# Recommendation tower on one core: a tenth table looked up on TensorE in three of eight blocks, second parts of tables made from copies in PSUM, and features packed 27 to a sample

### What does this kernel compute?

```python
e = jnp.stack([tbl_0[ids[:, 0]], ..., tbl_25[ids[:, 25]]], axis=1)          # (2048, 26, 128)
combined = jnp.concatenate((dense_features[:, None, :], e), axis=1)         # (2048, 27, 128)
interactions = jnp.einsum('bfd,bgd->bfg', combined, combined)
iu, ju = jnp.triu_indices(27, k=1)
z = jnp.concatenate((dense_features, interactions[:, iu, ju]), axis=1)      # 128 + 351
h = jnp.concatenate([z, dense_features], axis=1)                            # 607
h = jnp.maximum(h @ W_top1 + b_top1, 0.0)                                   # 512
h = jnp.maximum(h @ W_top2 + b_top2, 0.0)                                   # 256
y = h @ W_top3
```

### Which lines change?

- Table 20 (1250 rows) becomes a tenth small table. It is looked up in blocks 3, 5 and 7, and gathered in the others, so that six of the 274 gathers and their transposes go and three lookups of ten 125-row parts come (3 x 20 matmuls, 3 x 10 one-hot operations of VectorE).
- The second parts of the first nine tables were one subtraction each, with both inputs in SBUF. Now ScalarE first copies the raw table in pieces of at most 512 columns to a PSUM bank (20 copies, three banks in turn), and VectorE subtracts piece by piece with that copy as one input. The tenth is subtracted straight from SBUF.
- A pair of samples took 32 + 27 numbers in `feats`, with zeros between; now each takes 27, and the zeros between are not written.
- To make room, `diag` is one buffer, not two; `dense` has three buffers, not four; a raw table lies in `w2_sb` at first, and the tenth in `w2_sb` and `h2`, so `w2` and `w_pairs` are loaded later.
- In the tail the second layer of tile 14 stands between the two halves of the last products, no longer behind them.

```diff
-SMALL = (10, 13, 17, 19, 21, 23, 24, 25, 22)
+SMALL = (10, 13, 17, 19, 21, 23, 24, 25, 22, 20)
+LARGE = OTHERS[:15] + SMALL[9:] + OTHERS[15:] + SMALL[8:9]
+TENTH_IN = (3, 5, 7)
-LOOK_AT = ((0,), (1,), (2,), (3,), (4, NS), (5,), (6,), (7,))
+LOOK_AT = ((0,), (1,), (2,), (3,), (4, NINTH), (5,), (6, TENTH), (7,))
-TWO = W + SLOTS
-TWOS = P // 2
-FT = TWOS * TWO + 8
+FT = P * SLOTS + 8
+PIECES = tuple((k, a, min(a + BANK, CH[k] * D)) for k in (1, 3, 5, 7, 0, 2, 4, 6, NINTH) for a in range(0, CH[k] * D, BANK))
+STAGES = 3
-DENSE = 4
+DENSE = 3
 def gathers_of(t, k):
-    return CHUNK[k][1] - (k == NC - 1 and t >= JT)
+    return CHUNK[k][1] - (k == NC - 1 and t >= JT) - (k == NC - 2 and t // JT in TENTH_IN)
...
 # SyncE
+            sp.wait_ge(first_ids_ready, 1)
+            sp.wait_ge(look_full, NS - 1)
+            sp.wait_ge(lo_made, PIECES_OF[NS - 2][-1] + 1)
+            load_table(TENTH)
+                    if t == 0 and s == 1:
+                        sp.wait_ge(lo_made, PIECES_OF[NINTH][-1] + 1)
+                        sp.dma_start(w1_sb[0:PR, 0:PC * H1]..., w_pairs...).then_inc(w_in, 16)
+                    if t == 0 and s == 2:
+                        sp.wait_ge(tenth_lo_made, 1)
+                        sp.dma_start(w2_sb..., w2...).then_inc(w2_in, 16)
...
 # ScalarE
+            def stage(j):
+                if j >= STAGES:
+                    act.wait_ge(lo_made, j - STAGES + 1)
+                elif j:
+                    act.wait_ge(first_wanted_ready, 4 + 2 * j)
+                k, a, b = PIECES[j]
+                nc.scalar.activation(stage_bank(j), raw_table(k)[0][0][:, a:b], ACT.Copy).then_inc(raw_staged, 1)
...
+            finish_second_layer(LAST - 1)
             read_products(LAST, 1)
-            finish_second_layer(LAST - 1)
...
 # VectorE
+            def piece_of_second_part(j):
+                k, a, b = PIECES[j]
+                dve.wait_ge(hi_ready[k], 1)
+                dve.wait_ge(raw_staged, j + 1)
+                nc.vector.tensor_tensor(part_of(table_lo, k, a, b), stage_bank(j),
+                                        part_of(table_hi, k, a, b).bitcast(F32), ALU.subtract).then_inc(lo_made, 1)
             def second_part(k):
-                dve.wait_ge(hi_ready[k], 1)
-                nc.vector.tensor_tensor(part_of(table_lo, k), raw_table(k), part_of(table_hi, k).bitcast(F32),
-                                        ALU.subtract).then_inc(lo_ready[k], 1)
+                for j in PIECES_OF[k]:
+                    piece_of_second_part(j)
...
             second_part(0)
             one_hot(NS)
             second_part(2)
-            one_hot(NS + 1)
             second_part(4)
             second_part(6)
-            second_part(NS)
+            one_hot(NS + 1)
...
 # TensorE
             products(LAST, 0)
+            second_layer(LAST - 1)
             products(LAST, 1)
-            second_layer(LAST - 1)
```

More of the change, by code:

```diff
@@ L21 @@
 N_TABLES = 26
-SMALL = (10, 13, 17, 19, 21, 23, 24, 25, 22)
-SMALL_ROWS = (1000,) * 7 + (1250,) * 2
-LARGE = tuple(f for f in range(N_TABLES) if f not in SMALL) + SMALL[-1:]
+SMALL = (10, 13, 17, 19, 21, 23, 24, 25, 22, 20)
+SMALL_ROWS = (1000,) * 7 + (1250,) * 3
+OTHERS = tuple(f for f in range(N_TABLES) if f not in SMALL)
+LARGE = OTHERS[:15] + SMALL[9:] + OTHERS[15:] + SMALL[8:9]
+TENTH_IN = (3, 5, 7)
 CP = 125
@@ L30 @@
 NT, NG = len(SMALL), len(LARGE)
-NS = NT - 1
+NS = NT - 2
+NINTH, TENTH = NS, NS + 1
 SLOTS = 1 + NS + NG
 ORDER = (0,) + tuple(1 + f for f in SMALL[:NS]) + tuple(1 + f for f in LARGE)
-LOOK_AT = ((0,), (1,), (2,), (3,), (4, NS), (5,), (6,), (7,))
+LOOK_AT = ((0,), (1,), (2,), (3,), (4, NINTH), (5,), (6, TENTH), (7,))
 def tables_of(b):
-    return tuple(k for ks in LOOK_AT for k in ks if k < NS or b > 0)
+    return tuple(k for ks in LOOK_AT for k in ks if k < NS or k == NINTH and b > 0 or k == TENTH and b in TENTH_IN)
 LOOKS = tuple((b, k) for b in range(BLOCKS) for k in tables_of(b))
@@ L83 @@
 WHOLE_FIRST = (0, 2, 4, 6)
+PIECES = tuple((k, a, min(a + BANK, CH[k] * D)) for k in (1, 3, 5, 7, 0, 2, 4, 6, NINTH) for a in range(0, CH[k] * D, BANK))
+PIECES_OF = tuple(tuple(j for j, piece in enumerate(PIECES) if piece[0] == k) for k in range(NT))
+STAGES = 3
 TURN_AFTER = {2: 0, 3: 1, 5: 2, 6: 3, 7: 4}
 WANTED = 4
-DENSE = 4
+DENSE = 3
 def lookups_at(t, s):
@@ L94, in lookups_at, with slot_of @@
     return [LOOK_NO[b, k] for k in LOOK_AT[SEGS * (t % JT) + s] if (b, k) in LOOK_NO]
+def slot_of(k):
+    return 1 + (k if k < NS else NS + LARGE.index(SMALL[k]))
 def gathers_of(t, k):
-    return CHUNK[k][1] - (k == NC - 1 and t >= JT)
+    return CHUNK[k][1] - (k == NC - 1 and t >= JT) - (k == NC - 2 and t // JT in TENTH_IN)
 SIDES = 3
@@ L155, in tower_program @@
         picks = sb("picks", [NS, NS], F32R)
-        diag = [sb(f"diag{i}", [P, GROUPS * SLOTS]) for i in range(2)]
+        diag = sb("diag", [P, GROUPS * SLOTS])
         table = sb("table", [P, W * XW])
@@ L189, in tower_program @@
         w_in = sem("w_in")
+        w2_in = sem("w2_in")
         w1_ready = sem("w1_ready")
@@ L198, in tower_program @@
         hi_ready = [sem(f"hi_ready{i}") for i in range(NT)]
-        lo_ready = [sem(f"lo_ready{i}") for i in range(NT)]
+        raw_staged = sem("raw_staged")
+        lo_made = sem("lo_made")
+        tenth_lo_made = sem("tenth_lo_made")
         onehot_ready = sem("onehot_ready")
@@ L221, in tower_program @@
         tail_h2_ready = [sem(f"tail_h2_ready{i}") for i in range(2)]
-        def samples_at(at, some):
-            return bass.AP(tensor=feats[:, :].tensor, offset=at, ap=[[FEAT_TILES * FT, P]] + some + [[TWO, TWOS], [W, 2]])
         def slots_of(t, w, m):
-            return samples_at(t % FEAT_TILES * FT + w, [[1, m]])
+            at = t % FEAT_TILES * FT
+            return feats[:, at:at + P * SLOTS].rearrange("d (b w) -> d w b", w=SLOTS)[:, w:w + m, :]
         def slot_of_pair(v):
-            k = LOOKS[v][1]
-            return samples_at(LOOKS[v][0] % 2 * JT * FT + (1 + k if k < NS else SLOTS - 1), [[FT, JT]])
+            b, k = LOOKS[v]
+            at = b % 2 * JT * FT
+            return feats[:, at:at + JT * FT].rearrange("d (j x) -> d j x", j=JT)[:, :, 0:P * SLOTS]\
+                .rearrange("d j (b w) -> d w j b", w=SLOTS)[:, slot_of(k), :, :]
         def wanted_first(v):
@@ L240, in wanted_first, with part_of, stage_bank @@
                 return pairs[0:CP, 0:BS]
-            return diag[1][0:CP, (v - WANTED) * BS:(v - WANTED + 1) * BS]
+            return diag[0:CP, (v - WANTED) * BS:(v - WANTED + 1) * BS]
         def raw_table(k):
-            if k == NS:
-                return w1_sb[0:CP, 0:CH[k] * D]
-            if k == NS - 1:
[L248 to L252, removed]
+            n = CH[k] * D
+            if k == TENTH:
+                return (w2_sb[0:CP, :], 0, N1 * H2), (h2[0:CP, 0:n - N1 * H2], N1 * H2, n)
+            if k == NINTH:
+                return (w1_sb[0:CP, 0:n], 0, n),
+            if k == NS - 1:
+                return (table[0:CP, 0:n], 0, n),
+            if k == NS - 2:
+                return (w2_sb[0:CP, 0:n], 0, n),
+            return (feats[0:CP, 2 * FT + k * n:2 * FT + (k + 1) * n], 0, n),
+        def part_of(part, k, a=0, b=None):
+            return part[:, CH_AT[k] * D + a:CH_AT[k] * D + (CH[k] * D if b is None else b)]
+        def stage_bank(j):
+            a, b = PIECES[j][1:]
+            return (mlp, prod[2], prod[3])[j % STAGES][0:CP, 0:b - a]
         def row_nos_at(h):
@@ L289, in load_table @@
                 src = small_tables[k].rearrange("(p c) d -> p (c d)", c=CH[k])
-                for a, b in ((0, 112), (112, CP)):
-                    sp.dma_start(raw_table(k)[a:b, :], src[a:b, :]).then_inc(raw_in[k], 16)
+                for place, x, z in raw_table(k):
+                    for a, b in ((0, 112), (112, CP)):
+                        sp.dma_start(place[a:b, :], src[a:b, x:z]).then_inc(raw_in[k], 16)
             def load_dense(t):
@@ L302, in _ @@
             sp.dma_start(first_ids, small_ids[0, 0:NS, :]).then_inc(first_ids_in, 16)
-            for k in range(NT):
+            for k in range(TENTH):
                 load_table(k)
@@ L324, in _ @@
                             load_wanted(v + WANTED - 1)
+                    if t == 0 and s == 1:
+                        sp.wait_ge(lo_made, PIECES_OF[NINTH][-1] + 1)
+                        sp.dma_start(w1_sb[0:PR, 0:PC * H1].rearrange("p (c n) -> p c n", c=PC),
+                                     w_pairs.rearrange("c p n -> p c n")).then_inc(w_in, 16)
+                    if t == 0 and s == 2:
+                        sp.wait_ge(tenth_lo_made, 1)
+                        sp.dma_start(w2_sb[:, :].rearrange("p (c n) -> p c n", c=N1),
+                                     w2.rearrange("(c p) n -> p c n", c=N1)).then_inc(w2_in, 16)
                     if s == 1 and t + 2 < TILES:
@@ L363, in round_table @@
             def round_table(k):
-                act.wait_ge(raw_in[k], 32)
```

(89 more changed lines are left out.)

32 lines of the change are left out of this document (11 added, 21 removed).

### Where does the old version spend its time?

One profiled execution on the slowest core, in us unless ns is written; L12 is line 12 of the kernel. 1 busy time (PEld: TensorE's weight loads), 2 busy tenths in 40 slices (PEclk: granted clock), 3 DMA queues, 4 the chain that ended last, 5 costly groups with the idle time before them and its releaser, 6 DMA issues.

```text
span 372.8 us, 14756 instructions
## 1 busy us (share of the span) xinstructions
PE 350.2 (94%) x6474; PEld 330.1 (89%) x6474; DVE 242.4 (65%) x671; ACT 191.2 (51%) x343; POOL 264.8 (71%) x282
## 2 busy tenths in 40 slices
PE   8998979999999999997999999999999999998876
PEld 7797879998999999996999999899999999998766
DVE  5799994956859394973749567584839658470221
ACT  3476744545547464444645455564744465473532
POOL 6777777777777777777777777777777777777400
PEclk9999989999999999999999999999999999999999
DMA  8996264342333424333244433433334333222100
GB/s 180 251 252 196 59 197 98 82 101 73 79 86 86 95 70 99 88 84 78 76 95 81 98 76 79 89 87 93 80 91 83 88 81 93 58 53 57 40 4 0
DMA packets 25334, 35.02 MB, mean 94 GB/s; under 512 B 8507, under 2 KB 19155, under 8 KB 25271
## 3 DMA queue, kind: packets, MB, share of 16 engines
q0 software_dynamic: 8768, 17.97, 20.2%
q1 hardware_dynamic: 14422, 15.96, 17.6%
q10 hardware_dynamic: 2080, 0.15, 0.5%
HBM read 34.05 MB, written 0.01 MB: 91 GB/s over the span
## 4 chain that ended last, share of the span: by engine, by line
PE 80%; POOL 10%; issue 6%; DMA 2%; DVE 1%; ACT 0%
PE side L608 33%; PE prod L639 13%; PE mlp L659 11%; POOL rows L352 10%; PE side L619 8%; PE mlp L670 7%; PE mlp L661 4%; PE mlp L678 2%; DMA rows<-in_tbl,ids 1%; PE side L648 1%; PE prod L733 1%; DVE table L518 1%; PE side L740 0%; DMA ids<-in_gather_ids 0%; ACT diag L396 0%
## 5 line engine op out<-in xcount | busy, mean ns | idle before, releaser
L352 POOL DMA_INDIRECT rows<-in_tbl,ids x274 | 264.0, 963 | 84.5 <-issue 81.2
L504 DVE TENSOR_SCALAR onehot<-wanted,row_no 125x256 fp32r<-125x256 int32 (+1 forms) x564 | 174.8, 382 | 91.1 <-PE side L608 86.1
L608 PE MATMUL side<-onehot,table_hi 125*128 125x256 f32 x566 | 143.6, 292 | 3.7 <-DVE onehot L504 1.6
L608 PE MATMUL side<-onehot,table_lo 125*128 125x256 f32 x566 | 138.8, 283 | 0.1
L608 PEld LDWEIGHTS side<-onehot,table_hi 125*128 125x128 f32 x566 | 108.4, 192 | 7.2 <-issue 7.1
L608 PEld LDWEIGHTS side<-onehot,table_lo 125*128 125x128 f32 x566 | 108.8, 192 | 0.0
L372 ACT ACTIVATE feats<-side 128x256 f32<-128x256 f32 x71 | 46.8, 660 | 68.0 <-PE side L608 55.9
L379 ACT ACTIVATE feats<-side 128x512 f32<-128x512 f32 (+2 forms) x80 | 79.3, 1032 | 1.6 <-PE side L619 0.9
L639 PE MATMUL prod<-feats 128*27 128x27 f32 (+1 forms) x4096 | 53.9, 193 | 10.7 <-issue 6.4
L639 PEld LDWEIGHTS prod<-feats 128*27 128x27 f32 (+1 forms) x4096 | 44.6, 104 | 18.5 <-issue 11.8
L518 DVE STREAM_TRANSPOSE table<-diag 128x864 f32<-128x864 f32 x16 | 32.1, 2005 | 28.0 <-ACT diag L396 27.8
(11 more groups left out here) (54 smaller groups left out, 162.8 us busy)
## 6 DMA issues: line engine op xcount, KB each, us to landing
wanted<-in_small_ids SPq DMA_DIRECT2D x63, 128.0 KB
rows<-in_tbl,ids POOLq DMA_INDIRECT x274
feats<-in_tbl SPq DMA_DIRECT2D x7, 448.0 KB
dense<-in_dense_rows SPq DMA_DIRECT2D x16, 64.0 KB
w_sb<-in_w_pairs SPq DMA_DIRECT2D x1, 702.0 KB
table<-in_tbl SPq DMA_DIRECT2D x1, 560.0 KB
w_sb<-in_tbl SPq DMA_DIRECT2D x1, 560.0 KB
w_sb<-in_w SPq DMA_DIRECT2D x1, 512.0 KB
```

Source lines behind the costliest of these rows:

```text
L352: gp.indirect_dma_start(rows[:, q % SLOTS_OF_ROWS, f * D:(f + 1) * D], None, large_tables[g + f], bass.IndirectOffsetOnAxis(ap=ids[:, t, g ...
L504: made = nc.vector.tensor_scalar(onehot[v % 2][:, c - row_nos_at(h), :], wants, row_no[:, c:c + 1], None, ALU.is_equal)
L608: last = nc.tensor.matmul(look_bank(v)[:, 0:BS], part_of(part, k)[:, c * D:(c + 1) * D], onehot[v % 2][:, c, :], start=(c == 0 and part is ...
```

### How fast was the old version?

| what | value |
|---|---|
| time, median of 3 runs | 377.19 us (373.69 to 377.36) |
| profiled execution: its own time, its span | 374.63 us, 372.8 us |
| TensorE (PE) busy | 350.2 us, 94% of the span |
| GpSimd (POOL) busy | 264.8 us, 71% |
| VectorE (DVE) busy | 242.4 us, 65% |
| ScalarE (ACT) busy | 191.2 us, 51% |
| mean granted TensorE clock | 0.995 |

### What was expected?

TensorE was taken to set the pace, GpSimd beside it at nearly the same rate. 6.5 (lookups less transposes) - 0.7 (end) - 1.5 (earlier gathers) + 0.5 (startup) = +4.8 us on 377.2, so 382.0 us, range 375.5 to 387.5.

### Faster or slower?

Slower: a run takes 4.5% more time than it did.

| | before | changed |
|---|---|---|
| time, median of 10 runs | 374.77 us | 392.95 us |
| ratio, with its 95% interval | | 1.0446 (1.0404 to 1.0488) |
| span of the profiled execution | 372.8 us | 390.2 us |

A forecast was written before the change was run, and what follows sets the result against it.

The forecast's parts named there:

- the startup: Startup, VectorE nearly full: PSUM pieces cost about the old subtractions; later one-hots, ScalarE copies and late pair weights add 0.5 us.
- 1.5 us for earlier gathers: Stretch from 40 to 60 us, where TensorE idles 2.7 us: fewer and no slowed gathers save perhaps 1.5 us.
- a tail towards several: Startup: the added 0.5 us could turn out as large as several us.
- the moved second layer: Tail: moving the second layer of tile 14 between the last products was taken as neutral, no time either way.
- more work on TensorE is paid nearly in full: Tenth table's lookups on TensorE: 7.2 us of added matmuls less 0.7 us of removed transposes, plus 6.5 us.
- 0.7 us off at the end: End of the kernel, where TensorE waits 0.66 us for gathered rows: fewer gathers save at most 0.7 us.
- less work on GpSimd is worth little: Gathers on GpSimd: six removed, 7.5 us, but TensorE hardly waits for them, so little of it counts.
- The rival case: Tiles: gathers really hold TensorE, so removed and slowed ones come off, about 366 us; chance 0.12 for over 1% faster.
- the 3.5 us of GpSimd time: Startup gathers slowed beside VectorE's nine subtractions: about 3.5 us of GpSimd time, coming off the total only in the rival case.

### Why was the prediction wrong?

The change made the kernel 4.5% slower, 374.8 to 393.0 us; the prediction said slower, 382.0 us, with 375.5 to 387.5 as its range. The direction was right and the size was not: +4.8 us were forecast, and the profiled spans are 17.4 us apart. (It started from 377.2 us, the median of three runs; ten runs gave 374.8 us.)

**The main cause.** About half of the loss is the startup: TensorE reaches the lookups of tile 1 (36 matmuls) at 70.6 us, not at 61.7 us, mainly because VectorE now waits for copies by ScalarE. With everything of the tenth table removed and the rest of the change kept, TensorE still reached them at 70.9 us, in a kernel of 385.0 us. With ScalarE's 20 copies to PSUM left out and all else kept, it reached them at 65.0 us, which is 5.6 of the 8.9 us, and the time fell to 387.9 us, 5.3 us less by the ratios. The rest of the loss is 6.7 us between these lookups and the last products, all of it the tenth table's lookups, and 1.8 us in the tail.

**Step that failed: the startup, put at +0.5 us less 1.5 us for earlier gathers; it measured +8.9 us.** The prediction counted VectorE's busy time, which changed little: a piece of 512 took 0.68 us, so two of them 1.36 us beside 1.21 us of one old subtraction, and queued pieces overlap. It passed the delays over with "a tail towards several". What it did not count is the handshake. Each second part now waits for a copy by ScalarE, whose program is in fixed order. VectorE waited 7.3 us in six waits for copies; ahead of the nine old subtractions it had waited 0.2 us in all. The longest, 3.00 us at 42.1 us, was for a copy that stood behind the reading of products and the emptying of transposed rows, and 1.82 us at 52.0 us were for one that stood behind the emptying of a lookup. TensorE's waits from 40 to 66 us in the changed kernel are:

```profile
PE side L688 <- DVE onehot L565: 6.7, 2, 4.1
PE side L730 <- DVE pairs L602: 2.7, 1, 2.7
```

and in the kernel before:

```profile
PE side L608 <- DVE onehot L504: 1.6, 1, 1.6
PE side L619 <- DMA rows<-in_tbl,ids: 1.1, 2, 0.8
```

That is 9.4 us against 2.7 us. A load hangs on the end of this chain: the pair weights go where the ninth raw table lay, so their load was issued at 53.05 us, not at 44.52 us:

```profile
44.52 0.34 SPq L318 DMA_DIRECT2D w_sb<-in_w_pairs  x1
...
53.05 0.35 SPq L349 DMA_DIRECT2D w_sb<-in_w_pairs  x1
```

It landed at 58.7 us, and VectorE's wait for all the weights held the next one-hot columns 2.4 us. With that one wait moved to the tail, TensorE's wait ahead of the lookup behind it fell from 4.10 to 0.77 us and tile 1's lookups began 2.4 us earlier; in the time, 389.8 us, this isn't resolved.

**The 1.5 us for earlier gathers did not come.** The prediction drew them from TensorE's 2.7 us of idle time from 40 to 60 us, and said that TensorE waits for gathered rows only at the very end. The lines of the kernel before show otherwise: 1.1 us of that time were waits for rows, and 1.6 us were for one-hot columns, which no gather shortens. The gathers did come earlier (the fortieth started at 51.6 us, not at 55.7 us), but TensorE, held by VectorE, no longer waited for them. The 0.66 us of waiting for rows at the end did go.

**What idling cost on top.** Behind each long gap TensorE's granted clock was low. Windows of the changed kernel (stretch, PE, PEld, DVE, ACT, POOL busy, granted clock, DMA):

```profile
47.00:51.00 4.00, 4.00 (x21) 4.00 (x22) 3.13 (x9) 2.02 (x4) 3.09 (x4) 0.57 0.85 229
53.00:61.00 8.00, 1.27 (x10) 1.00 (x9) 5.52 (x14) 4.10 (x7) 6.17 (x7) 0.76 0.60 169
61.00:64.50 3.50, 3.42 (x17) 3.42 (x18) 3.50 (x10) 0.00 (x0) 2.59 (x4) 0.56 0.16 43
64.50:68.00 3.50, 3.50 (x33) 3.45 (x31) 3.50 (x12) 0.68 (x1) 2.86 (x3) 1.00 0.46 138
```

TensorE did 1.27 us of work in the 8 us to 61 us, and the next 3.5 us were granted 0.56 of full speed, mostly the level of 1.2 GHz. A lookup of 16 matmuls took 3.49 and 3.69 us there, and 1.91 us at full clock, as in this line of the kernel before:

```profile
68.49 1.91 PE side L608 x16
```

The Trainium skill has this in "TensorE: Matmul & The Clock Gate", section "What's actually happening": a gated clock of 1.2 GHz is the resting state, and activity lifts it to 2.4 GHz; the trace agrees with these two levels, 3.49 against 1.91 us for the same work.

**Step that failed: the moved second layer, called neutral; it cost 1.7 us.** The layer used to fill TensorE's wait while ScalarE and VectorE made the last pairs. Moved ahead, it leaves TensorE busy only 2.12 us of the 5 us from 376 to 381 us, and the last first layer runs at a granted clock of 0.57:

```profile
381.00:385.00 4.00, 4.00 (x24) 4.00 (x23) 0.35 (x1) 0.73 (x2) 0.00 (x0) 0.57 0.01 4
```

Its 24 matmuls took 4.57 us; with the layer put back alone they took 2.94 us, and the stretch from the last products to the end 17.26 us, not 18.95 us. The whole time of that kernel, 391.2 us, doesn't resolve this; the traces do.

**Step that held: more work on TensorE is paid nearly in full.** Forecast were 7.2 us for 60 matmuls less 0.7 us of transposes, +6.5 us, and 0.7 us off at the end; measured were +6.7 us between tile 1's lookups and the last products. Without the tenth table's lookups that stretch was 292.8 us, beside 293.9 us before and 300.6 us changed, and in two kernels with the old startup and tail rebuilt it was 293.9 us without the lookups and 300.7 us with them. By the whole times the lookups cost 8 us (384.0 us without them), a little more than by the marks; the difference is within the spread of the runs. The sum is not made up as forecast, though. The stretch in the kernel before and in the changed one (PE, PEld, DVE, ACT, POOL busy, granted clock, DMA) is:

```profile
61.68:355.61 293.93, 283.70 (x5461) 270.06 (x5460) 186.74 (x524) 153.78 (x279) 218.24 (x230) 1.00 0.35 81
70.61:371.25 300.64, 289.34 (x5514) 275.76 (x5513) 197.00 (x554) 160.25 (x282) 203.58 (x214) 1.00 0.32 77
```

TensorE's work grew by 5.6 us, less than the 6.5 us, and 1.1 us more are idle. New there are short waits for one-hot columns and for ScalarE's copies, 3.4 us in all, which the forecast put at nothing; that the number came out is in part luck.

**Step that held: less work on GpSimd is worth little.** The rival case, in which gathers hold TensorE and the time falls to 366 us, is excluded: GpSimd's wait for TensorE rose from 1.8 to 17.9 us, and TensorE no longer waits for rows at the end. (Its 34 x 1.25 us are 42.5 us, not 42.6; nothing hangs on this.) The slowed gathers did vanish. Before, four gathers of the startup took 1.55 to 2.02 us where others took 0.95, among them this one of GpSimd's timeline, which started beside a VectorE subtraction with both inputs in SBUF:

```profile
32.12 2.02 POOL L352 DMA_INDIRECT rows<-in_tbl,ids  x1 [0.30 <-issue]
```

After the change none past the first took over 1.1 us. "SBUF — State Buffer" of the Trainium skill, section "SBUF: two separate sides", says that a VectorE operation with two SBUF inputs and a GpSimd operation that reads SBUF take turns at a shared pair of ports; the slow gathers, and their absence with an input in PSUM, agree. So the 3.5 us of GpSimd time that the prediction counted were saved, but on an engine that was not the limit. Nor were the copies needed for most of it: with the same short pieces subtracted straight from SBUF, no gather past the first took over 1.35 us, and the fortieth started at 53.4 us, against 55.7 us before and 51.6 us with the copies.

**What stays open.** With the old startup rebuilt in the changed kernel, tile 1's lookups came at 65.7 to 66.9 us, not 61.7 us, with TensorE waiting 4.4 to 4.8 us for rows. The gathers were issued in time. The chunk of rows that TensorE waited for had its last gather at 47.3 us, before at 48.1 us, but in the two chains of waits that show it this gather took 6.6 and 7.0 us to land, and TensorE transposed the chunk from 53.9 and 54.3 us, before from 51.65 us. In each of these kernels a second large load ran beside the pair weights: the tenth table, or, where that was left out, `w2` (16 us later than before). That such a load crowds the gathers is likely and was not isolated. It doesn't act in the changed kernel, where TensorE had no wait for rows. How the 3.3 us that stay without the copies divide over order, late weights and late rows was not taken apart.

### What carries over to other kernels?

When a step of one engine is split over two, look at where the second engine's part stands in its fixed program, and follow everything that hangs on the end of the step, loads into reused buffers above all; equal busy time says nothing on it. Before work is taken off an engine, check that another engine waits for it: here GpSimd's own wait for TensorE grew from 1.8 to 17.9 us. Work that fills a wait on TensorE can keep its clock up, so moving it can cost the wait and also the speed of what follows.

### What did the runs show of the hardware?

A wait of TensorE is paid again in the work behind it. The wait of 4.10 us was followed by 16 matmuls in 3.49 us, not 1.91, another 1.6 us. Even with no single wait over 1.6 us, TensorE's work in the stretch from 376 to 381 us of the tail (2.12 of 5 us) was followed by a granted clock of 0.57, where 3.77 us of work in 5.8 us before (359.0 to 364.8 us) left it at 1.00. A wait of the same length does not always do it: behind 2.1 us of idling within the last products, the 16 matmuls of the second layer took 2.05 us in two kernels and 3.0 to 3.5 us in three others.

Nine whole subtractions from SBUF (1.21 to 1.48 us each) went with four gathers of 1.55 to 2.02 us; the same work in pieces of 512 columns, still from SBUF, with none over 1.35 us.
